# Own-edge stage of a graph layer: x_l put into PSUM by ScalarE, the end of the stage summed by TensorE, and the mixer's first steps inside it

### What does this kernel compute?

```python
xn = _layernorm(x)                                    # x: 3125 x 256, 100000 edges with 16 attributes
def _gatv2(x, edge_index, edge_attr, W_l, b_l, W_r, b_r, W_e, att, bias):     # 4 heads of 64
    x_l, x_r = x @ W_l.T + b_l, x @ W_r.T + b_r       # split into heads
    loop_attr = segment_sum(edge_attr, dst) / clip(deg, 1)     # every node gets an edge to itself
    ...
    s = leaky_relu(x_l[src] + x_r[dst] + e_attr @ W_e.T, 0.2)
    alpha = einsum('ehc,hc->eh', s, att)
    ex = exp(alpha - segment_max(alpha, dst)[dst])
    alpha = ex / (segment_sum(ex, dst)[dst] + 1e-16)
    return segment_sum(alpha[..., None] * x_l[src], dst) + bias
gnn = xn + silu(_gatv2(xn, ...))
mix = 4 layers of (x + linear_attn(layernorm(x) * g1 + b1), x + gelu(h @ W1 + b1) @ W2 + b2)   # on xn
x = x + gnn + mix
x = x + ffn(layernorm(x))                             # one shared and 8 private experts, top 2
```

### What does the change do?

- The windows' x_l stays in SBUF from where it was computed (`g_xl`) instead of being read back at the start of the stage; 16 of the 28 windows lend their place to the staging of edge attributes and are read back once, on the sync queue, when the rounds of the edge stage are over and before the steps of its tail.
- ScalarE copies x_l of a pair of windows into PSUM, and TensorE adds only the product with x_r on top (`start=False`). Six products ahead of the loop put the banks in order.
- The end: ScalarE scales seven own windows, VectorE 21. For 21 windows, in chunks of three, TensorE sums bias, weighted sum and own row in PSUM, and ScalarE takes SiLU from there; the last seven windows are added by VectorE.
- GpSimd makes the mixer's first scalings of 20 tiles inside the stage, TensorE turns two of the five groups there, ScalarE writes them out with scale and shift, and the mixer's first Wk, Wq, Wv, Wo are loaded there.
- The stage doesn't wait for its four stores; the mixer's readers of them do.
- Tiles share places in a new array `low` so that all of this fits.

```diff
@@ -242,9 +242,9 @@
 
             def load_attn(l):
                 for i, name in ((1, "Wk"), (0, "Wq"), (2, "Wv")):
-                    sp.dma_start(wqkv[:, :, i * D:(i + 1) * D], chunked(picked(w[name], l))).then_inc(s["m_key_w" if i == 1 else "m_attn_w"], 16)
-                sp.dma_start(wo[:, :, :], chunked(picked(w["Wo"], l))).then_inc(s["m_attn_w"], 16)
-                sp.dma_start(bias[:, 0, :], picked(w["bo"], l).unsqueeze(0).broadcast_to([P, D])).then_inc(s["m_attn_w"], 16)
+                    sp.dma_start(wqkv[:, :, i * D:(i + 1) * D], chunked(picked(w[name], l))).then_inc(kept["m_key_w" if i == 1 else "m_attn_w"], 16)
+                sp.dma_start(wo[:, :, :], chunked(picked(w["Wo"], l))).then_inc(kept["m_attn_w"], 16)
+                sp.dma_start(bias[:, 0, :], picked(w["bo"], l).unsqueeze(0).broadcast_to([P, D])).then_inc(kept["m_attn_w"], 16)
...
@@ -255,7 +255,7 @@
                 sp.dma_start(bias[:, 1, :], picked(w["b2"], l).unsqueeze(0).broadcast_to([P, D])).then_inc(s["m_ff_w"], 16)
 
             sp.sem_inc(s["m_ln1_w"], 32)
-            load_attn(0)
+            sp.dma_start(bias[:, 0, :], w["bo"][0].unsqueeze(0).broadcast_to([P, D])).then_inc(kept["m_attn_w"], 16)
             load_ff(0)
             with sp.Fori(0, DEPTH - 1) as l:
...
@@ -306,7 +306,6 @@
                 p.sem_inc(s["m_seen"], 1)
                 p.dma_start(group(xx_d, g), parts[:, 0, :, :]).then_inc(s["m_xx"], 16)
 
-            parts_of(0)
             def rstd_of(n):
                 rstd_side(p, s, "m_ln", n, ve, rstd, mhalf[:, 0:GT])
...
@@ -317,6 +316,9 @@
 
             for l in range(DEPTH):
                 rstd_of(2 * NG * l)
+                if l == 0:
+                    p.wait_ge(kept["e_stored"], 64)
+                    parts_of(0)
 
                 def q_norm(g):
...
@@ -456,8 +458,6 @@
                 transposes(PER_T * l + FILL_LN1[g], lambda j: row(KK, g, j), "m_ln_out", 50 * l + LN1_DONE[g], outs)
 
             pe.wait_ge(s["m_const"], 3)
-            for g in range(2):
-                ln1_turned(0, g, 0)
             with pe.Fori(0, DEPTH) as l:
 
...
@@ -475,7 +475,7 @@
                         ins = pe.matmul(pO0[0:P, 256 + k * 128:256 + (k + 1) * 128], ones[:, 0:P], kdiag[:, k, :], start=True, stop=True)
                     ins.then_inc(s["m_kmax_rows"], 1)
 
-                pe.wait_ge(s["m_key_w"], 16 * l + 16)
...
@@ -547,8 +547,6 @@
 
         @block.scalar
         def _(a):
-            for t in range(2 * GT, 4 * GT):
-                a.activation(KK[:, t, :], XS[:, t, :], ACT.Copy, scale=scale0[:, t:t + 1]).then_inc(s["m_first_out"], 1)
             with a.Fori(0, DEPTH) as l:
                 def rows_out(n, g, tiles):
                     for j in tiles:
@@ -567,6 +565,7 @@
 
                 for g in range(NG):
                     rows_out(0, g, range(GT))
+                a.wait_ge(kept["e_stored"], 64)
                 rows_out(1, 0, range(GT))
                 rows_out(1, 1, (0, 1, 2, 3))
...
@@ -712,21 +711,8 @@
                 norm(n, lambda j: row(XS, g, j), dst)
 
 
-            for name, k in (("m_t_out", 1), ("m_o_out", 2), ("m_gelu", 2)):
+            for name, k in (("m_t_full", 2), ("m_t_out", 3), ("m_o_out", 2), ("m_gelu", 2), ("m_ln_out", 7 * GT)):
                 v.sem_inc(s[name], k)
-
-            for g in range(2):
-                if g:
-                    v.wait_ge(s["m_ln_out"], GT)
-                    v.sem_inc(s["m_ln_out"], GT)
-                for j in range(GT):
-                    t = g * GT + j
-                    v.tensor_scalar(KK[:, t, :], XS[:, t, :], scale0[:, t:t + 1], None, ALU.mult).then_inc(s["m_ln_out"], 1)
-            v.wait_ge(s["m_ln_out"], 3 * GT)
-            v.wait_ge(s["m_first_out"], GT)
-            v.sem_inc(s["m_ln_out"], 2 * GT)
-            v.wait_ge(s["m_first_out"], 2 * GT)
-            v.sem_inc(s["m_ln_out"], 2 * GT)
 
             def ln1_out(l, g, ln=ln1):
...
@@ -859,14 +845,12 @@
                     add_rows(l, NG - 1, OUT_LAST, 1, 2 * NG - 1)
 
             v.wait_ge(s["m_ln1_w"], 32)
-            for g in range(2):
-                ln1_out(0, g)
             with v.Fori(0, DEPTH - 1) as l:
                 layer(l, False)
...
@@ -880,17 +864,19 @@
         def kept(name, shape, dt=F32):
             return keep.enter_context(nc.sbuf_tensor(name, shape, dt))
 
-        XRW = kept("g_xr", [128, NW, GD])
+        XRW = low[:, 0:NW * GD].rearrange("p (w d) -> p w d", w=NW)
+        DLX = low[:, NW * GD:NW * GD + ITEMS]
+        we = low[0:ED, NW * GD + ITEMS:NW * GD + ITEMS + GD]
+        lt = low[:, NW * GD + ITEMS + GD:LOOP_LOW]
+        of_ring = low[:, LOOP_LOW:]
+        XL = kept("g_xl", [WN, NW, GD])
         SRCX = kept("g_srcx", [TE, ITEMS], I32)
-        DLX = kept("g_dlx", [TE, ITEMS])
         WP = kept("g_wp", [1, ITEMS // IG], I32)
         attx = kept("g_attx", [128, GD])
-        we = kept("g_we", [ED, GD])
         bias = kept("g_bias", [WN, D])
 
 
         with ExitStack() as c:
...
@@ -1331,7 +1314,7 @@
                 M = sb("b_m", [TE, 2, IG, MW])
                 OH = sb("b_oh", [TE, 2, IG, WN])
                 TIX = sb("a_tix", [RI, 1], I32)
-                STG = sb("a_stage", [RI, 2, ED * TE])
+                STG = XL[0:RI, STAGE_W:, :].rearrange("p w d -> p (w d)")[:, 0:2 * ED * TE].rearrange("p (n e) -> p n e", n=2)
                 node = sb("a_node", [128, 1])
                 nodes = sb("b_nodes", [TE, WN])
                 pS = c.enter_context(nc.psum_tensor("a_pS", [128, IG, 512], F32))
@@ -1453,8 +1436,10 @@
                             sp.dma_start(M[:, t % 2, :, EA0:EA0 + ED], ea_d[four(base, t - WEIGH), :].rearrange("i (e c) -> e i c", c=ED)).then_inc(s[f"b_ea{t % 2}"], 16)
 
                     rounds(sp, slot)
+                    sp.wait_ge(s["s_staged"], 32 * ROUNDS)
+                    sp.dma_start(XL[:, STAGE_W:, :], xl_d.rearrange("(w p) d -> p w d", p=WN)[:, STAGE_W:, :]).then_inc(s["e_xl"], 16)
                     tail(slot)
-                    sp.wait_ge(s["s_staged"], 32 * ROUNDS)
+                    sp.wait_ge(s["e_xl"], 16)
                     for k in range(2):
                         sp.wait_ge(s[f"a_db{k}"], 16 * (STEPS // 2 + 1))
...
@@ -1753,11 +1738,11 @@
                 def sb(name, shape, dt=F32):
                     return c.enter_context(nc.sbuf_tensor(name, shape, dt))
 
-                XL = sb("e_xl", [WN, NW, GD])
-                EO = sb("e_own_scores", [WN, NW, GD])
+                LW, EW, SUMS = 4, 2, 3
+                S = sb("e_s", [WN, NW, D])
+                EO = sb("e_own_scores", [WN, 2, EW, GD])
                 deg1 = sb("e_deg1", [WN, NW])
-                laT = sb("e_laT", [128, NW * WN])
-                S = sb("e_s", [WN, NW, D])
+                laT = lt[:, 0:NW * WN]
                 la = S[:, :, 0:128]
                 own = sb("e_own", [WN, NW, GH])
                 none = sb("e_none", [WN, NW])
@@ -1765,33 +1750,45 @@
                 m = sb("e_m", [WN, NW, GH])
                 e12 = sb("e_e12", [WN, 2, NW, GH])
                 den = sb("e_den", [WN, NW, GH])
+                ones = sb("e_ones", [1, WN])
                 pL = c.enter_context(nc.psum_tensor("e_pL", [128, 2, 512], F32))
                 pE = c.enter_context(nc.psum_tensor("e_pE", [128, 6, 512], F32))
-                LW, EW = 4, 2
-                SUMS = 3
                 HALF, QUARTER = NW // 2, NW // 4
                 PAIRS_H = HALF // EW
+                LAST_PAIR = NW // EW
+                CW = 3
+                CHUNKS = 3 * QUARTER // CW
+                QUARTER_DONE = [-(-(n + 1) * QUARTER // CW) for n in range(3)] + [CHUNKS + 1]
                 block = c.enter_context(nc.Block())
-                wide = lambda a: a.rearrange("p w (h d) -> p (w h) d", h=GH)[:, :, 0:HD]
-                heads = lambda a: a.rearrange("p w (h d) -> p (w h) d", h=GH)
+                of_heads = lambda a: a.rearrange("p w (h d) -> p w h d", h=GH)
+                feats = lambda a: of_heads(a)[:, :, :, 0:HD]
                 column = lambda k: ACC[:, :, 0:GD].rearrange("p w (h d) -> p w h d", h=GH)[:, :, :, HD + k]
+                quarter = lambda n: slice(n * QUARTER, (n + 1) * QUARTER)
+                ln1_turned = lambda k, j: pE[:, 4 + k, j * 128:j * 128 + P] if j < GT - 1 else pL[:, 0, k * 128:k * 128 + P]
+                chunk_sums = lambda c: pE[0:WN, 2 * (c % 2):2 * (c % 2) + 2, :].rearrange("p b n -> p (b n)")[:, 0:CW * D]
 
...
                 @block.sync
                 def _(sp):
-                    for n in range(4):
-                        at = slice(n * NW // 4, (n + 1) * NW // 4)
-                        sp.dma_start(XL[:, at, :], xl_d.rearrange("(w p) d -> p w d", p=WN)[:, at, :]).then_inc(s[f"e_xl{n}"], 16)
                     for k, v1 in enumerate(ln1_of):
                         sp.dma_start(ln1[:, k, :], v1).then_inc(s["e_ln1"], 16)
                     for q in range(NG):
```

(225 more changed lines are left out.)

37 lines of the change are left out of this document (11 added, 26 removed).

### What did one profiled run look like?

One profiled execution on the slowest core, in us unless ns is written; L12 is line 12 of the kernel. 1 busy time (PEld: TensorE's weight loads), 2 busy tenths in 40 slices (PEclk: granted clock), 3 DMA queues, 4 the chain that ended last, 5 costly groups with the idle time before them and its releaser, 6 DMA issues. The chain is left out here.

```text
span 3152.6 us, 50842 instructions
## 1 busy us (share of the span) xinstructions
PE 2933.5 (93%) x13612; PEld 2361.5 (75%) x13613; DVE 1838.6 (58%) x3640; ACT 1497.9 (48%) x4942; POOL 1188.1 (38%) x1152
## 2 busy tenths in 40 slices
PE   6799999999999998579999999999999999999999
PEld 4567777777767776367788778778878888888998
DVE  5688888888888887765438543834564342111103
ACT  2188888888888887641223222222322222222232
POOL 4677777777777773023103100400020002222200
PEclk9899999999999999789999999999999989999999
DMA  7677777777777775331100110000010053333451
GB/s 224 181 182 181 182 185 180 177 181 183 183 187 187 182 183 104 106 88 33 33 19 26 41 40 30 9 1 16 30 55 1 1 176 102 115 123 115 139 156 41
DMA packets 288628, 345.06 MB, mean 109 GB/s; under 512 B 155176, under 2 KB 213655, under 8 KB 284512
## 3 DMA queue, kind: packets, MB, share of 16 engines
q1 hardware_dynamic: 232813, 174.79, 21.1%
q0 software_dynamic: 53632, 157.89, 19.7%
q10 hardware_dynamic: 2064, 10.81, 1.1%
HBM read 298.03 MB, written 44.37 MB: 109 GB/s over the span
## 5 line engine op out<-in xcount | busy, mean ns | idle before, releaser
L1489 POOL DMA_INDIRECT a_g<-xl_d,a_ix x480 | 467.1, 973 | 150.9 <-issue 112.6
L1618 ACT ACTIVATE b_m<-a_g,c_pcx 128x64 f32<-128x64 f32 x1856 | 454.5, 333 | 0.0
L1523 PE MATMUL b_pM<-b_m,b_oh 128*112 128x281 f32 x1680 | 444.1, 403 | 8.4 <-DVE g_acc L1663 4.2
L1489 POOL DMA_INDIRECT XS<-xl_d,a_ix x344 | 337.5, 981 | 110.4 <-issue 92.9
L1656 DVE SCALAR_TENSOR_TENSOR a_r<-a_pS,g_attx 128x528 f32<-128x528 f32 x420 | 294.8, 704 | 140.2 <-PE a_pS L1510 75.2
L1523 PEld LDWEIGHTS b_pM<-b_m,b_oh 128*112 128x112 f32 x1680 | 291.1, 177 | 105.9 <-issue 12.0
L2302 ACT ACTIVATE f_hid<-f_pH,f_b 128x256 f32<-128x256 f32 (+3 forms) x360 | 162.1, 451 | 420.6 <-PE f_pH L2188 416.2
L125 POOL TENSOR_TENSOR m_rstd<-m_ve,m_mhalf 125x5 f32<-125x5 f32 x41 | 48.0, 1170 | 805.6 <-DVE m_ve L111 805.6
L1618 ACT ACTIVATE b_m<-XS,c_pcx 128x64 f32<-128x64 f32 x1424 | 348.5, 333 | 0.0
L451 PE MATMUL m_pH<-m_h,m_w 128*128 128x313 f32 (+1 forms) x1280 | 342.3, 426 | 4.5 <-DVE m_h L631 4.5
L1509 PE MATMUL a_pS<-g_xr,a_lt 128*128 x840 | 270.8, 405 | 53.3 <-DMA XS<-xl_d,a_ix 28.6
(11 more groups left out here) (424 smaller groups left out, 4586.4 us busy)
## 6 DMA issues: line engine op xcount, KB each, us to landing
a_db<-dl_d SPq DMA_DIRECT2D x212, 224.0 KB
f_w<-in_ffn_W1p SPq DMA_DIRECT2D x16, 1024.0 KB
wide_w<-in_ffn_W1p SPq DMA_DIRECT2D x16, 1024.0 KB, 4.8
m_w<-in_mix_W SPq DMA_DIRECT2D x8, 1024.0 KB
f_w<-in_ffn_W2p SPq DMA_DIRECT2D x8, 1024.0 KB
a_g<-xl_d,a_ix POOLq DMA_INDIRECT x480, 3.5
a_lt<-eat_d SPq DMA_DIRECT2D x214, 32.0 KB, 4.3
eat_d<-a_stage SPq DMA_DIRECT2D x15, 448.0 KB
```

The source lines that it names most:

```text
L1489: p.indirect_dma_start(out=gathered(t)[:, j, :], out_offset=None, in_=xl_d, in_offset=bass.IndirectOffsetOnAxis(ap=IX[:, t // BSTEPS, n:n ...
L1523: ins = pe.matmul(pM[0:WN, h, 0:MW], OH[:, b, j, :], M[:, b, j, :], start=(j == 2 * h), stop=(j == 2 * h + 1))
L1618: ins = a.activation(m[:, j, part], gathered(ts)[:, j, part], ACT.Copy, scale=of[:, first + j, h, 0:1])
```

### What were the times without the change?

| what | value |
| --- | --- |
| median of 3 runs | 3159.56 us (3159.09 to 3159.65) |
| the profiled execution | 3154.67 us, span 3152.6 us |
| busy over the span | PE 2933.5 (93%), PEld 2361.5 (75%), DVE 1838.6 (58%), ACT 1497.9 (48%), POOL 1188.1 (38%) |
| 1278 to 1308 us | PE 29.30, DVE 18.63, ACT 8.28 us busy of 30.00; granted clock 0.92 |
| 1308 to 1348 us | PE 0.00, DVE 27.23, ACT 29.49 us busy of 40.00; granted clock 0.52 |
| 1348 to 1360 us | PE 8.10, DVE 6.41, ACT 6.15 us busy of 12.00; granted clock 0.59 |

### What was expected?

The own-edge stage was taken as a chain without overlap, the mixer after it as TensorE-bound and unchanged. First projection 16 to 17 us earlier, less 2 us for the reload, gave 3145 us, between 3137 and 3153.

### What happened to the run time?

The edit cost 0.63% of the run time.

The change makes the kernel slower. The median is 3181.76 us (15 runs, 3161.52 to 3189.37) against 3157.12 us for the kernel before (15 runs, 3152.37 to 3161.23); the ratio is 1.0063, with an interval of 1.0042 to 1.0084. The runs fall into two groups: 7 between 3161.5 and 3169.3 us, with a mean granted clock of TensorE of 0.978 to 0.982, and 8 between 3181.8 and 3189.4 us, with 0.971 to 0.973. The median is the lowest time of the second group, so its exact place is chance; but all 15 runs are slower than all 15 of the kernel before. The profiled execution, 3185.13 us with a span of 3183.4 us, is one of the second group.

What follows compares the result with a forecast made beforehand.

Steps and rivals of the forecast that it cites:

- the 63 products: End of the own-edge stage: TensorE runs 63 products of 256 columns, after chunks can start near 1303.
- the strongest way to the other side: Reload holds up the tail some 8 us, chunks run at half clock, twice 28 us: about 3168 us; slower 0.03.
- a late tail of the edge stage: Edge tail, before the own-edge stage: x_l reload ahead of its small loads on the same queue delays it some 8 us.
- The start of the chunks: End of the own-edge stage: after ScalarE's seven own windows, 6.8 us, chunks can start near 1303.
- The scores: Own-edge stage: first sum near 1276 instead of 1281.5; fourteen pairs and first half's weights end near 1297 instead of 1309.7.
- a pair: Scores: VectorE's gate (0.71) and reduction (0.69) set the pace, about 1.25 us for each pair of windows.
- ScalarE as the source of x_l: Scores: x_l, already in SBUF, is copied into PSUM by ScalarE; first sum near 1276 instead of 1281.5.
- two products a pair instead of four: Scores: a pair of windows costs TensorE two matmuls instead of four, so VectorE takes over the pace.
- the first turns and weight loads inside the stage: Start of the mixer: first turns and weights are already there, so projection starts near 1340, 16 to 17 us earlier.
- stores that nobody waits for: End of the own-edge stage: stores not awaited, so projection starts near 1340 after the stage ends near 1337.
- The first projection: Start of the mixer: near 1340 instead of 1356.3, 16 to 17 us earlier; the mixer from there is unchanged.
- The reload of x_l: Edge tail: 16 windows of x_l read again ahead of the tail's small loads on the same queue; 2 us allowed.

Runs made afterwards that it cites:

- the filler: 24 products nobody reads put on TensorE before the chunks: on the kernel after, 3166.67 us; with the bias through the 112-row identity too, 3153.21 us.

### Why was the prediction wrong?

The forecast was 3145 us, 12 us below the 3157.12 us of the kernel before (and 15 below the 3159.56 us of its first three runs); the kernel became slower, 3181.76 us against 3157.12 (ratio 1.0063).

**The main cause is the clock of TensorE in the chunks that sum bias, weighted rows and own rows: idle time ahead of them let it fall, and what held it down is the bias product with one row.** In the trace after, the clock is 0.50 (1.2 GHz) from 1317 to 1384 us and the chunks take 67.2 us. With the bias put through the 112-row identity instead, the same 63 products and idle time still ahead of them, the clock was back at 1.00 within 4 us, the chunks took 30.5 us and the kernel 3152.45 us. With the summing by TensorE undone alone, VectorE doing it, the kernel took 3152.89 us. The page "TensorE: Matmul & The Clock Gate" of the Trainium skill says in "What's actually happening" that the gate is set by how busy the engine has been recently. With busy as the profile counts it, the trace does not bear that out: TensorE was busy 10.00 us of each 10 in these chunks and the clock stayed at 0.50. Nor does it in the kernel before, where the expert router's 100 instructions of 8 columns and 128 rows kept TensorE busy from 2547.7 to 2564.1 us and the clock fell from 1.00 to 0.50 within them. With 112 rows and 256 columns in all products it rose. Whether the one row itself keeps the clock down, or the pause of 0.68 us at each change between one row and 112, no run separates.

**The step that failed** is the time of these chunks. The forecast had 28 us for the 63 products, 2 us for the turns between them and "2 to 3 us while its clock recovers", some 32 in all; it took 67.2. A half clock for all of it was named as the strongest way to the other side, but only together with a late tail of the edge stage, and with a chance of 0.03 for slower. Its price was also added up wrong: 28 us more in the chunks and 6 more for the tail, with no recovery to pay for, make some 3176 us out of the 3145, and not 3168. Two terms were missing:

- The clock did not recover within the stretch. The kernel has 7 runs near 3166 us and 8 near 3187, with mean clocks of 0.978 to 0.982 and 0.971 to 0.973, which fits a clock that comes back in some executions and not in others; only one at 3185 us was traced. The groups lie 22 us apart, less than the 31 us between chunks at half and at full clock (67.2 and 36.0), so in the faster ones too a part may have run at half clock. With 24 products that nobody reads put ahead of the chunks, and the one-row products kept, the chunks of the traced execution (3160.47 us) ran at 1.00, but the median was 3166.67 us and two of ten runs took 3190 and 3200 us.
- A product of one row is dearer at either level. The price of 0.44 us was read from 128-row products, and at full clock 112-row products took as much. But with one of three products having one row, the three took 1.66 us at full clock instead of 1.30, and 3.10 us instead of 2.56 at half clock, since at each change of the number of rows the weight load comes 0.34 us late at full clock and 0.68 at half. So even at full clock the chunks with their turns took 36.0 us and not 30. The same page, in "Why this matters for your kernels", gives a single product of 32 rows the time of one of 128; no run here has 32 rows, and for one row between products of 112 the trace shows the difference above.

**The start of the chunks, forecast at 31 us after the stage's start, came at 37.5 us.** The scores took 28.4 us instead of 25: the first one came after 5.3 us instead of 4, and a pair took 1.42 us instead of 1.25. The two instructions of a pair, 0.71 and 0.69 us, add up to 1.40, so 1.25 was too little from the start. On top of that came a collision that the forecast did not have: GpSimd's scalings of 1280 elements ran beside VectorE, whose instructions of 0.22 us took 2.29 and 2.36 us and two passes of 2.02 us took 4.16 and 4.14. In a kernel with the bias through 112 rows that leaves out four fifths of these scalings (16 of 20 tiles), the chunks started 33.7 us after the stage instead of 40.3 and the kernel took 3147.42 us instead of 3152.45. Of these 6.6 us, 5.1 lie behind the scores; that they shorten the whole kernel is likely, but the intervals of the two ratios overlap. The page "GPSIMD Engine Reference" of the Trainium skill, in its specifications, says that GpSimd's SBUF interfaces are shared with VectorE and contend with instructions of VectorE that have two SBUF inputs or run in a 2-port mode. In the trace after all the stretched ones have two inputs, and it agrees; with the filler ahead of the chunks one with a single input was stretched too, 2.22 us instead of 0.19, and no run shows in which mode it ran.

**What held:** ScalarE as the source of x_l, two products a pair instead of four, the first turns and weight loads inside the stage, and stores that nobody waits for. The first projection followed the end of the last SiLU (1386.5 us) after 3.2 us, where 3 were forecast, and what comes after it took 1793.6 us against 1796.3. The own-edge stage with 112-row products is 7.5 us shorter than before, with the small scalings 15.2 us.

**What stays open:** of these 7.5 us the whole kernel shows some 5, and of the 15.2 some 12. The stage starts at 1279.4 to 1288.0 us in the seven traces with the change and at 1272.3 in the only one without. The reload of x_l, allowed 2 us in the forecast, does not explain it: with one window read back instead of 16 the kernel took 3153.06 us, and the stage started at 1286.3. Most of the delay is there before the reload: the last load of `c_breaks`, which the rounds of the edge stage repeat, is issued at 1205.0 us in the trace before and at 1208.9 to 1217.5 in the seven others. Single traces are a poor measure here. Those with the 112-row bias alone, with it and the filler, and with it and the small scalings are of the slowest execution of their kernel (3161.33, 3161.68 and 3158.78 us), and in them what follows the first projection took 1800.4 to 1801.9 us, against 1793.6 to 1796.3 in the others. Whether the edge stage became longer or only varies by this much was not settled.

### What carries over to other kernels?

A product with one row, to spread a bias, looks like the cheapest thing TensorE can do. Where a broadcast copy of the bias is in SBUF anyway, send it through the identity that the neighbouring products use: same count, no change of rows, and the clock came back in 4 us where it had stayed down for 67. Before work is moved to TensorE behind an idle stretch, price it at the half clock for its whole length, and ask if its products have the rows and columns of those that were seen to bring the clock back. And before work is moved to GpSimd "for free", look at what VectorE does then: short instructions on the critical path took ten times as long here.
